# Two-layer graph attention: opening queue order, mask copies on ScalarE, values of two heads at a time, and one copy moved

## The diff under test

In the opening, the copies of mask tiles 0 to 2 go to ScalarE with a semaphore of their own (gta_ok), ScalarE copies the transposed input of batch 1 after its fifth score activation, TensorE's degree matmuls stand ahead of the front of batch 1, and VectorE's test for empty rows and its front of batch 1 come at later tiles. GpSimd makes the values of two heads at a time in two buffers of two heads: the two multiplications stay apart, the two subtractions cover both heads, and the wait for the mask (hm_ok) becomes one for VectorE's comparison (ccmp_v). In the last step of the first layer, ScalarE's input copy of batch 6 stands ahead of comparison 0.

```diff
--- before.py
+++ after.py
@@ -42,6 +42,7 @@
 T_FINISH, T_X1T, T_PROJ = 2, 3, 4
 DVE_FINISH1, DVE_NORM1 = 5, 7
 PE_LAST = 5
+MA = 3
 PE_X1T, PE_PROJ, PE_XIN, PE_FRONT, PE_MAX = 1, 4, 5, 6, 7
 
 
@@ -160,7 +161,7 @@
         Hm = [sb(f"Hm{q}", [P, NT, N], FP8) for q in range(2)]
         C += [sb(f"C{q}", [P, NT, N], U8) for q in range(2, NC)]
 
-        V = [sb(f"V{q}", [P, NT, VW, 3]) for q in range(4)]
+        V = [sb(f"V{q}", [P, NT, 2, VW, 3]) for q in range(2)]
 
         Sb = sb("Sb", [P, NT, H, VW])
 
@@ -200,6 +201,7 @@
         adj_ld = [sem(f"adj_ld{s}") for s in range(4)]
         w_ld, const_ok = sem("w_ld"), sem("const_ok")
         gi_ok, gT_ps, gt_ok, gtn_ok = sem("gi_ok"), sem("gT_ps"), sem("gt_ok"), sem("gtn_ok")
+        gta_ok = sem("gta_ok")
         deg_ps, empty_ok = sem("deg_ps"), sem("empty_ok")
         wT_ps, wT_ok, wa_ps, w_ok = sem("wT_ps"), sem("wT_ok"), sem("wa_ps"), sem("w_ok")
         lp_lnk, set_lnk = sem("lp_lnk"), sem("set_lnk")
@@ -428,36 +430,39 @@
 
             vl = Links(pool, v_lnk, 2)
 
-            def values(b, h):
-
-
-                n = b * H + h
-                vl.begin(n)
-                if h == 0:
+            def values(b, g):
+
+
+                n = b * H + g * 2
+                m = b * (H // 2) + g
+                vl.begin(m)
+                if g == 0:
                     pool.wait_ge(xp_ok, b + 1)
                     pool.wait_ge(bexp_ok, b + 1)
-                if not (isinstance(b, int) and n < 4):
-                    pool.wait_ge(hd_ps, n - 3)
-                if not (isinstance(b, int) and n < 2):
-                    pool.wait_ge(hm_ok, n - 1)
-                v = V[h % 4]
-                vl.link(pool.tensor_tensor(v[:, :, :, 0].rearrange("p t (k f) -> p t k f", k=2),
-                                           xp[:, :, bass.ds(n, 1), :].to_broadcast([P, NT, 2, KW]),
-                                           BD[:, :, bass.ds(n, 1), :].rearrange("p t o k -> p t (o k)").unsqueeze(3)
-                                           .to_broadcast([P, NT, 2, KW]), ALU.mult))
-                hi = v[:].bitcast(BF16).rearrange("p t f (k u) -> p (t f) k u", u=2)[:, :, :, 1]
-                w = v[:].rearrange("p t f k -> p (t f) k")
+                if not (isinstance(b, int) and m < 2):
+                    pool.wait_ge(hd_ps, n - 2)
+                if not (isinstance(b, int) and m < 1):
+                    pool.wait_ge(ccmp_v, n - 1)
+                v = V[g % 2]
+                for e in range(2):
+                    last = pool.tensor_tensor(v[:, :, e, :, 0].rearrange("p t (k f) -> p t k f", k=2),
+                                              xp[:, :, bass.ds(n + e, 1), :].to_broadcast([P, NT, 2, KW]),
+                                              BD[:, :, bass.ds(n + e, 1), :].rearrange("p t o k -> p t (o k)").unsqueeze(3)
+                                              .to_broadcast([P, NT, 2, KW]), ALU.mult)
+                vl.link(last)
+                hi = v[:].bitcast(BF16).rearrange("p t e f (k u) -> p (t e f) k u", u=2)[:, :, :, 1]
+                w = v[:].rearrange("p t e f k -> p (t e f) k")
                 vl.link(pool.tensor_tensor(w[:, :, 1], w[:, :, 0], hi[:, :, 0], ALU.subtract))
                 pool.tensor_tensor(w[:, :, 2], w[:, :, 1], hi[:, :, 1], ALU.subtract).then_inc(V_ok, 1)
                 vl.end()
 
             def l1_batch(b):
-                for h in range(H):
-                    values(b, h)
+                for g in range(H // 2):
+                    values(b, g)
                     if is_first(b):
-                        if h == T_FINISH:
+                        if g == T_FINISH // 2:
                             rsqrt_shift(BS - 1)
-                    elif h == H - 1:
+                    elif g == H // 2 - 1:
                         rsqrt(b - 1)
             l1_batch(0)
             with pool.Fori(1, BS) as b:
@@ -588,8 +593,8 @@
                     normalise(b - 1, 1 - q)
                     copy_es(b - 2)
                     tables(b - 2)
+                    copy_x1T(b - 1)
                     compare(0, 0)
-                    copy_x1T(b - 1)
                     compare(0, 1)
                     copy_es(b - 1)
                     return
@@ -611,13 +616,22 @@
                     copy_es(b - 2)
                     tables(b - 2)
 
+            def mask_copy(t):
+                act.wait_ge(gT_ps, t + 1)
+                a.activation(Gt[:, :, t * P:(t + 1) * P],
+                             OUT[:, t % 2, :].bitcast(BF16).rearrange("p (c i) -> p c i", c=NT), ACT.Copy,
+                             saturate=False).then_inc(gta_ok, 1)
+
             copy_xT(0, 0)
+            mask_copy(0)
+            mask_copy(1)
             copy_h(0, 0)
+            mask_copy(2)
             score_terms(0, 0)
-            scores(0, 0, None)
-            copy_xT(1, 1)
+            scores(0, 0, {4: lambda: copy_xT(1, 1)})
             copy_h(1, 1)
-            act.wait_ge(gt_ok, NT)
+            act.wait_ge(gt_ok, NT - MA)
+            act.wait_ge(gta_ok, MA)
             act.wait_ge(w_ok, 1)
             act.wait_ge(gT_ps, NT)
             l0_steps(act, step)
@@ -710,7 +724,7 @@
                     if t >= 2:
                         dve.wait_ge(gT_ps, t - 1)
                     v.tensor_scalar(Gi[t % 2], adj_in[t % 4], 0, EDGE, ALU.is_gt, ALU.mult).then_inc(gi_ok, 1)
-                    if t >= 1:
+                    if t > MA:
                         mask_copy(t - 1)
 
             def empty_rows():
@@ -942,12 +956,14 @@
             front_terms(0)
             mask_tiles(3, NT)
             mask_copy(NT - 1)
-            dve.wait_ge(gt_ok, NT)
+            dve.wait_ge(gt_ok, NT - MA)
+            dve.wait_ge(gta_ok, MA)
 
             def front_second():
                 front_max(1)
                 front_sums(1, 1)
-            scores(0, 0, {2: empty_rows, 4: front_second, 7: lambda: front_terms(1)})
+            scores(0, 0, {5: empty_rows, 7: front_second})
+            front_terms(1)
             l0_steps(dve, step)
             kl = Links(dve, k_lnk, 3)
             tl = Links(dve, t_lnk, 1)
@@ -1181,8 +1197,10 @@
 
                 for t in range(t0, t1):
                     pe.wait_ge(gi_ok, t + 1)
-                    if t >= 2:
-                        pe.wait_ge(gt_ok, t - 1)
+                    if t >= 2 + MA:
+                        pe.wait_ge(gt_ok, t - 1 - MA)
+                    elif t >= 2:
+                        pe.wait_ge(gta_ok, t - 1)
                     for c in range(NT):
                         last = nc.tensor.transpose(OUT[:, t % 2, :].bitcast(BF16)[:, c * P:(c + 1) * P],
                                                    Gi[t % 2][:, c * P:(c + 1) * P], identb[:])
@@ -1197,13 +1215,14 @@
             spread_s1(0)
             mask_transposes(4, NT)
             transpose_x(1, 1, 0)
-            front(1, 1)
-            pe.wait_ge(gt_ok, NT)
+            pe.wait_ge(gt_ok, NT - MA)
+            pe.wait_ge(gta_ok, MA)
             for k in range(2):
                 for c in range(NT):
                     last = mm(OUT[:, k, :], ones_sq[:], Gt[:, c, k * 512:(k + 1) * 512],
                               start=c == 0, stop=c == NT - 1)
             last.then_inc(deg_ps, 1)
+            front(1, 1)
             spread_max(1)
             spread_s1(1)
             l0_steps(pe, step)
@@ -1216,10 +1235,11 @@
                 n = b * H + h
 
                 pe.wait_ge(hm_ok, n + 1)
-                pe.wait_ge(V_ok, n + 1)
+                if h % 2 == 0:
+                    pe.wait_ge(V_ok, b * (H // 2) + h // 2 + 1)
                 if not (isinstance(b, int) and n < 2):
                     pe.wait_ge(red_ok, n - 1)
-                hi = V[h % 4][:].bitcast(BF16).rearrange("p t f (k u) -> p t (f k) u", u=2)[:, :, :, 1]
+                hi = V[h // 2 % 2][:, :, h % 2].bitcast(BF16).rearrange("p t f (k u) -> p t (f k) u", u=2)[:, :, :, 1]
                 csn = csum3[:, bass.ds(n, 1), :, :].rearrange("p o f k -> p (o f k)")
                 W3 = VW * 3
                 for t in range(NT):
```

## What the kernel has to compute

```python
def gnn0(x, adj, W, a):                      # first layer, one head
    h = x @ W
    e = leaky_relu((h @ a1)[:, :, None] + (h @ a2)[:, None, :], 0.2)
    att = softmax(where(adj > 0, e, -9e15), axis=-1)
    return elu(att @ h)

def gnn1(x, adj, prior, W, a_src, a_dst, beta_tilde, W_out):   # second layer, 8 heads of 16
    xp = einsum('bnd,hdf->bhnf', x, W)
    e = leaky_relu(e_src[..., :, None] + e_dst[..., None, :], 0.2)   # e_src, e_dst: xp with a_src, a_dst
    e = e + (softplus(beta_tilde) * log(prior + 1e-6))[:, None]
    att = softmax(where(adj > 0, e, min), axis=-1)
    return concat_heads(att @ xp) @ W_out.T

x = layernorm(x + gnn0(x, adj, ...))        # x: (8, 1024, 128) float32, adj: (1024, 1024) int32
x = layernorm(x + gnn1(x, adj, adj, ...))
```

## Where the time went without the edit

| What | us |
|---|---|
| Median of 3 runs | 712.96 (711.28 to 714.89) |
| The profiled execution, device time | 715.05 |
| Its span | 713.3 |
| Busy: TensorE, VectorE, ScalarE, GpSimd | 594.9, 606.5, 558.3, 234.4 |

### Its profile

The page is one execution under the profiler, slowest core; times in us unless marked ns, Lnnn a source line. Parts: engine busy times, 40 slices in busy tenths (PEclk is TensorE's granted clock), DMA queues, the critical chain, the costliest instruction groups (busy, mean ns, idle before and its releaser), DMA issues.

```text
span 713.3 us, 24872 instructions
## 1 busy us (share of the span) xinstructions
PE 594.9 (83%) x10612; PEld 570.0 (80%) x10612; DVE 606.5 (85%) x1020; ACT 558.3 (78%) x645; POOL 234.4 (33%) x268
## 2 busy tenths in 40 slices
PE   4549979988987768759897997997997997998963
PEld 3438879988986668759897997997997997998962
DVE  3855868988988459959999999999999999999962
ACT  2708876976883676779999999999899998999600
POOL 5000112202210311914444453453454445444601
PEclk9669999999998979879999998999999999999996
DMA  6700031133025222133224223223224233242021
GB/s 228 203 0 1 1 89 48 45 91 90 2 60 147 68 62 64 31 128 116 93 89 125 93 93 121 93 94 123 108 89 140 91 98 118 91 132 82 3 61 29
DMA packets 57058, 61.35 MB, mean 86 GB/s; under 512 B 5760, under 2 KB 47744, under 8 KB 56960
## 3 DMA queue, kind: packets, MB, share of 16 engines
q1 hardware_dynamic: 39200, 50.90, 22.5%
q10 hardware_dynamic: 17760, 8.95, 4.6%
HBM read 50.66 MB, written 8.65 MB: 83 GB/s over the span
## 4 chain that ended last, share of the span: by engine, by line
PE 39%; DVE 32%; issue 14%; ACT 11%; POOL 1%; DVEq 1%; DMA 1%; SPq 0%; POOLq 0%; ACTq 0%
PE HH L1230 8%; PE OUT L1230 7%; DVE C L924 6%; ACT Pt L518 6%; DVE Hm L934 6%; DVE Pt L784 5%; PE HH L1232 4%; PE OUT L1232 4%; DVE Sb L961 4%; PE OUT L1099 3%; DVE yout L994 2%; DVE stats L789 2%; PE HH L1119 1%; PE HH L1249 1%; ACT Rb L510 1%
## 5 line engine op out<-in xcount | busy, mean ns | idle before, releaser
L567 ACT ACTIVATE C<-srow,cmpq 128x1024 uint8<-128x1024 f32 x363 | 378.9, 1136 | 2.3 <-PE OUT L1100 1.6
L934 DVE SCALAR_TENSOR_TENSOR Hm<-C,Gt 128x2048 int32<-128x2048 int32 x64 | 151.2, 2362 | 15.8 <-PE HH L1232 7.1
L1230 PE MATMUL HH<-V,Hm 128*128 128x102 bf16 x2048 | 148.8, 217 | 0.0
L1230 PE MATMUL OUT<-V,Hm 128*128 128x102 bf16 x2048 | 142.8, 212 | 0.0
L1099 PE MATMUL OUT<-hA,Pt 128*128 128x129 f32 x1024 | 129.8, 283 | 6.8 <-DVE hp L808 6.8
L1099 PEld LDWEIGHTS OUT<-hA,Pt 128*128 128x128 f32 x1024 | 125.2, 198 | 8.7 <-issue 6.4
L924 DVE TENSOR_SCALAR C<-srow,cmpq 128x1024 uint8<-128x1024 f32 x149 | 130.5, 921 | 0.1
L1230 PEld LDWEIGHTS HH<-V,Hm 128*128 128x128 fp8e4 x2048 | 117.4, 101 | 0.0
L444 POOL TENSOR_TENSOR V<-xp,BD 128x272 f32 (+1 forms) x64 | 43.6, 681 | 212.8 <-DVE Hm L934 212.8
L1230 PEld LDWEIGHTS OUT<-V,Hm 128*128 128x128 fp8e4 x2048 | 112.2, 98 | 0.2
L1232 PE MATMUL HH<-V,GtN 128*128 128x51 bf16 x2048 | 98.7, 190 | 0.0
(11 more groups left out here) (155 smaller groups left out, 735.8 us busy)
## 6 DMA issues: line engine op xcount, KB each, us to landing
srow<-es_scratch SPq DMA_DIRECT2D x64, 512.0 KB, 3.8
xin<-in_x_dram SPq DMA_DIRECT2D x8, 512.0 KB, 6.3
Pt<-in_adj_dram SPq DMA_DIRECT2D x8, 512.0 KB, 5.6
xres<-in_x_dram SPq DMA_DIRECT2D x8, 512.0 KB, 5.3
xres<-x_scratch ACTq DMA_DIRECT2D x8, 512.0 KB, 6.9
out_dram<-yout ACTq DMA_DIRECT2D x8, 512.0 KB, 3.6
x_scratch<-x1b SPq DMA_DIRECT2D x7, 512.0 KB, 3.8
cmpq<-cmps SPq DMA_DIRECT2D x16, 32.0 KB, 3.5
```

Of the source, the lines that this page charges most:

```text
L567: last = a.activation(C[h % NC][:, c, :], srow[h % 4][:], ACT.Sigmoid, scale=STEEP, bias=cmpq[h // 4][:, h % 4, 0, c:c + 1])
L934: v.scalar_tensor_tensor(Hm[h % 2][:].rearrange("p t n -> p (t n)").bitcast(I32), C[h % NC][:].rearrange("p t n -> p (t n)").bitcast(I32), ...
L1230: mm(o, Hm[h % 2][:, c, t * P:(t + 1) * P], hi[:, c, :], start=False, stop=False)
```

## Measured

The edit saved 1.3% of the run time.

The changed kernel took 705.8 us (median of 4 runs, 699.6 to 707.07), beside 713.83 us for the kernel before in its 4 runs: a ratio of 0.9874 (95% interval 0.9832 to 0.9915), or 8 us faster. The four runs took 699.6, 705.62, 705.98 and 707.07 us. The profiled execution took 705.98 us, its span 704.2 us.

What follows compares the result with a forecast made beforehand. VectorE was taken to pace the opening, and VectorE and ScalarE to be nearly always busy in the second layer. Sum: 713 - 9.5 (opening) - 5 (moved copy) - 1 (batch 0) = 697.5 us, between 690 and 706 us.

Steps and rivals of the forecast that it cites:

- the reasoning on the second layer: Second layer: values of two heads at a time leave GpSimd's work almost the same and only move it; 0 us counted.
- The opening: Opening: nearly all of VectorE's 9.58 us idle before the empty-row test should go; 9.5 us counted.
- The moved copy: First layer's last step: TensorE's 5.18 us wait and about 2 us of slow projection go; 5 us counted of 7.
- the deduction for ScalarE's full queue: Moved input copy of batch 6: ScalarE's queue gains only 3 to 4 us, so 5 us counted instead of 7.
- The gain of 1 us forecast for head 3 of batch 0: Second layer, batch 0: values of head 3 no longer stand behind the last layer norm's rsqrt; 1 us gained.
- The strongest case for the other side: Second layer: longer GpSimd blocks lengthen each of 64 masks by 0.47 us, 30 us in all, about 727 us; slower: chance 0.03.

## Afterwards

### Why the forecast direction held and the time came out 8 us higher

The forecast was 697.5 us within 690 to 706 us; 705.8 us lies at the very edge of that range. The direction was right, but the gain was 8 us where 15.5 us had been forecast, and one term of the sum is to blame. One of the four runs, 707.07 us, lies outside the range. That the median lies within it is owed to the width of the range and not to the reasoning on the second layer, which was wrong.

The opening was forecast to bring 9.5 us, since VectorE stood idle for 9.58 us until TensorE had made the degree matmuls, which were queued behind a projection that waited for a late copy on ScalarE. That step was right. With only the opening changed the kernel took 704.36 us against 713.21 us, 8.9 us less. The missing part is visible in the trace: the terms of batch 1 now come after the last score and not under it, so the wait before the next score grew by 1.2 us, from 3.13 to 4.32 us.

The moved copy was forecast to bring 5 us of the 7 us by which TensorE's wait and its slow projection would shrink. It brought 6 to 7 us: 704.36 us with only the opening changed, 698.04 us with opening and copy changed. The mechanism was right: the wait of 5.18 us went, and the projection fell from 4.21 to 2.23 us, since the granted clock behind the wait had been 0.50 and is now 1.00 there. Only the deduction for ScalarE's full queue was somewhat too large.

The second layer was forecast to stay as it was, because making the values of two heads at a time leaves GpSimd's work the same and would "only move it". This is the step that failed. The move is what costs. With opening and copy kept and the values one head at a time, the kernel took 698.04 us, against 705.8 us with the pairs; the kernel before with only the pairs added took 720.73 us against 714.3 us. The profile before already held the reason: 56 of GpSimd's 64 blocks of values were released by the end of a mask. The new wait, for a comparison that was made long before, released 2 blocks of 32. Of the others, 26 start when TensorE ends a head, which is also what lets VectorE begin a mask, and 12 of the 32 start while a mask runs. There the two engines don't share: a multiplication of 0.66 us that starts just after a mask stands still until the mask has ended, and its pair's subtractions are pushed on towards the next mask, which then takes 2.74 us instead of 2.28 us. Where a pair starts beside comparisons, these grow (three took 3.73 us, where 2.07 us is their time alone) and the mask behind them takes up to 3.23 us. Single heads lengthened comparisons as much, however, and only the masks cost more in sum. VectorE, which was busy for 96% of the seven batches between the first and the last combination of heads (340.07 of 354.18 us), had 3.8 us more to do there: 7.1 us more for masks (127.4 to 134.5 us), and somewhat less for comparisons and combinations. The seven batches took 4.5 us longer.

The main cause of the shortfall is thus where the pairs start, not that they are pairs. With the same pairs released by the end of a mask, the kernel took 691.21 us, 14.6 us less than the changed kernel and 6.8 us less than with one head at a time. And values of one head, released without regard to the mask, took 705.04 us against 698.04 us with that wait.

The Trainium skill, "SBUF — State Buffer", section "SBUF: two separate sides", says that VectorE and GpSimd contend for one pair of ports, which whichever starts first holds for its whole instruction, while the other blocks; VectorE takes part with instructions in a two-port mode or with two SBUF inputs. The trace agrees: two multiplications behind the start of a 2.29 us mask took 3.29 us instead of 1.28 us, a mask that began 0.58 us before a subtraction ended took 2.74 us instead of 2.28 us, and the sum of parts, which reads PSUM, kept its 1.00 us beside GpSimd.

The gain of 1 us forecast for head 3 of batch 0 was not kept. TensorE's wait of 6.00 us for its values went, but it then waited 5.16 us at the same head for VectorE's sum of parts, and the next comparisons ran beside a GpSimd block (three took 4.09 us, where they had taken 3.27 us). From its first head to the first combination of heads, the second layer took 72.30 us in the changed kernel, against 71.24 us with the same opening and copy and single heads.

The strongest case for the other side, that the longer blocks would fall under the masks and cost 30 us, named the right place and was too large: the mean mask grew by 0.11 us, not by 0.47 us, since only some of the masks start while GpSimd is at work: 18 of the 64 took 2.7 us or more, and 11 had done so before. Eight of the 18 grew by more than the forecast 0.47 us, to about 3.23 us, behind a subtraction that now covers two heads.

### What to carry to other kernels

A wait on a helper engine that looks like mere buffer bookkeeping may be what keeps its work off the busy engine's expensive instructions. Before it is relaxed, look in the trace at what released the helper's blocks, and at what the busy engine does beside them: here GpSimd belongs beside VectorE's work on PSUM, and not beside comparisons and masks in SBUF. When the helper's work is gathered into larger blocks, choose the semaphore that starts a block by what will run beside it.

### What the runs showed of the hardware

- GpSimd's multiplication of 128x272 took 0.65 to 0.68 us alone and 2.67 us when it started 0.15 us after a mask of 2.29 us (the next instruction started 2.74 us behind it): it lost almost exactly the rest of the mask, and the mask lost nothing.
- In the changed kernel 46 masks took about 2.28 us, 10 about 2.74 us and 8 about 3.23 us; each of the last two kinds began while a GpSimd instruction was running, those of 3.23 us beside a subtraction of 128x544. Comparisons beside GpSimd went from 0.69 us each (three in 2.07 us) to 1.36 us (three in 4.09 us).
- Behind an idle time of 5.18 us TensorE's granted clock was 0.50, and 16 matmuls took 4.21 us; at 1.00, without the idle time, they took 2.23 us.
- ScalarE's copy of a transposed mask tile from PSUM took 1.00 to 1.03 us, where VectorE takes 1.22 us.
- One wait on GpSimd, with the same arithmetic, was worth 14.6 us with pairs (705.8 against 691.21 us) and 7 us with single heads (705.04 against 698.04 us).
